# Gathered rows as pairs of f16 parts, and a router two groups further behind its norms

### Which function is being tuned?

```python
edge_index = jnp.stack([src, dst])
xn = _layernorm(x, axis=-1)
x = x + gnn(xn, edge_index, ...) + mix(xn[None], ...)[0]
x = x + ffn(_layernorm(x, axis=-1)[None], ...)[0]

def gnn(x, edge_index, W, b, gamma, beta):
    deg = segment_sum(ones, dst);  dinv = rsqrt(deg)
    h = x @ W.T
    out = segment_sum((dinv[src] * dinv[dst])[:, None] * h[src], dst) + b
    return relu(layer_norm(out, gamma, beta))
```

### Which lines change?

The table in HBM keeps its size, but each f32 number becomes two f16 numbers, the high part of 256 times the row and the rest. ScalarE makes the high parts and VectorE the low parts of each chunk of five tiles before it is stored. The one-hot matrices become f16, and each of the eight f32 products of a group becomes two f16 products, one for each part; the factor 1/256 goes into the masks with which the window is added. The router of a chunk is run two groups later than before (chunk 3 one group later; the last two as before).

```diff
-    ROUTED = {26: 0, 34: 1, 40: 2, 48: 3, 51: 4, 53: 5}
+    ROUTED = {28: 0, 36: 1, 42: 2, 49: 3, 51: 4, 53: 5}
...
-        hot = [room(GT // 2 * P).rearrange("p (j n) -> p j n", j=GT // 2) for _ in range(2)]
+        hot = [room(GT // 4 * P).bitcast(F16).rearrange("p (j n) -> p j n", j=GT // 2) for _ in range(2)]
...
-        ring = room(SLOTS * GT * D).rearrange("p (s c) -> p s c", s=SLOTS * GT)
+        ring_all = room(SLOTS * GT * D)
+        ring = ring_all.rearrange("p (s c) -> p s c", s=SLOTS * GT)
+        ring_pair = ring_all.bitcast(F16).rearrange("p (s h c) -> p s h c", s=SLOTS * GT, h=2)
+        table_pair = ring_pair[:, 0:T, :, :]
...
             for c in range(NC):
-                sp.wait_ge((table_ready, table_ready_act)[c % 2], c // 2 + 1)
+                sp.wait_ge(table_ready, c + 1)
                 sp.dma_start(table[c * CHUNK * P:(c + 1) * CHUNK * P, :].rearrange("(t p) d -> p t d", p=P),
-                             acc[:, c * CHUNK:(c + 1) * CHUNK, :]).then_inc(table_stored, 16)
+                             ring[:, c * CHUNK:(c + 1) * CHUNK, :]).then_inc(table_stored, 16)
...
-            for c in range(1, NC, 2):
+
+            def scale_rows(c):
                 for t in range(c * CHUNK, (c + 1) * CHUNK):
                     ins = s.activation(acc[:, t, :], xn[:, t, :], ACT.Copy, scale=dinv[:, t:t + 1])
-                ins.then_inc(table_ready_act, 1)
+                ins.then_inc(rows_scaled_act, 1)
+
+            def high_rows(c):
+                act.wait_ge((rows_scaled, rows_scaled_act)[c % 2], c // 2 + 1)
+                a = slice(c * CHUNK, (c + 1) * CHUNK)
+                s.activation(table_pair[:, a, 0, :], acc[:, a, :], ACT.Copy, scale=UP).then_inc(rows_high, 1)
+
+            scale_rows(1)
+            high_rows(0)
+            high_rows(1)
+            scale_rows(3)
+            for c in range(2, NC):
+                high_rows(c)
...
                     for j in range(half):
-                        ins = mm(bank[g_ % 2][:, 0:D], hot[h][:, j, :], ring[:, g_ % SLOTS * GT + (h * half + j), :],
-                                 start=(h == 0 and j == 0), stop=(h == 1 and j == half - 1))
+                        for part in range(2):
+                            ins = mm(bank[g_ % 2][:, 0:D], hot[h][:, j, :], ring_pair[:, g_ % SLOTS * GT + (h * half + j), part, :],
+                                     start=(h == 0 and j == 0 and part == 0), stop=(h == 1 and j == half - 1 and part == 1))
...
-            for c in range(0, NC, 2):
+
+            def scale_rows(c):
                 a = slice(c * CHUNK, (c + 1) * CHUNK)
                 v.tensor_tensor(acc[:, a, :], xn[:, a, :], dinv[:, a].unsqueeze(2).to_broadcast([P, CHUNK, D]),
-                                ALU.mult).then_inc(table_ready, 1)
+                                ALU.mult).then_inc(rows_scaled, 1)
+
+            def low_rows(c):
+                dve.wait_ge(rows_high, c + 1)
+                a = slice(c * CHUNK, (c + 1) * CHUNK)
+                v.scalar_tensor_tensor(table_pair[:, a, 1, :], acc[:, a, :], UP, table_pair[:, a, 0, :],
+                                       ALU.mult, ALU.subtract).then_inc(table_ready, 1)
+
+            for c in range(0, NC, 2):
+                scale_rows(c)
+            for c in range(NC):
+                low_rows(c)
...
-            step(v.tensor_scalar(mhi[:, :], mlo[:, :], -1.0, 1.0, ALU.mult, ALU.add))
+            step(v.tensor_scalar(mhi[:, :], mlo[:, :], -1.0 / UP, 1.0 / UP, ALU.mult, ALU.add))
+            step(v.tensor_scalar(mlo[:, :], mlo[:, :], 1.0 / UP, None, ALU.mult))
```

More of the change, by code:

```diff
@@ L376, in gps_layer @@
         table_ready = sem("table_ready")
-        table_ready_act = sem("table_ready_act")
+        rows_scaled = sem("rows_scaled")
+        rows_scaled_act = sem("rows_scaled_act")
+        rows_high = sem("rows_high")
         dinv_ready = sem("dinv_ready")
@@ L865, in _ @@
                         for j in range(GT):
-                            ins = mm(bank[0][:, 0:D], hot[j // (GT // 2)][:, j % (GT // 2), :], ring[:, j, :],
-                                     start=(j == 0), stop=(j == GT - 1))
+                            for part in range(2):
+                                ins = mm(bank[0][:, 0:D], hot[j // (GT // 2)][:, j % (GT // 2), :], ring_pair[:, j, part, :],
+                                         start=(j == 0 and part == 0), stop=(j == GT - 1 and part == 1))
                         ins.then_inc(wide_summed, 1)
@@ L1280, in _ @@
                         held(dve, passed, wide_summed, n + 2)
-                        v.tensor_tensor(acc[:, b, :], acc[:, b, :], bank[0][:, 0:D], ALU.add).then_inc(wide_added, 1)
+                        v.scalar_tensor_tensor(acc[:, b, :], bank[0][:, 0:D], 1.0 / UP, acc[:, b, :], ALU.mult, ALU.add).then_inc(wide_added, 1)
                         held(dve, passed, wide_added, n + 2)
```

### What did one profiled run look like?

The page is one execution under the profiler, slowest core; times in us unless marked ns, Lnnn a source line. Parts: engine busy times, 40 slices in busy tenths (PEclk is TensorE's granted clock), DMA queues, the critical chain, the costliest instruction groups (busy, mean ns, idle before and its releaser), DMA issues.

```text
span 1231.0 us, 25528 instructions
## 1 busy us (share of the span) xinstructions
PE 952.5 (77%) x7703; PEld 786.8 (64%) x7704; DVE 655.9 (53%) x1693; ACT 381.4 (31%) x971; POOL 578.0 (47%) x539
## 2 busy tenths in 40 slices
PE   5886656689978599699599553259999999999993
PEld 5875535467766488577487443147777777777782
DVE  5862344346564746735744544955555555555551
ACT  1320232122232423322411211024454444545451
POOL 0007777667777767736447500023334334333321
PEclk9997867779988789879789685569999999999997
DMA  8135866667667433423325405012223233332324
GB/s 210 52 108 154 296 197 222 229 210 234 206 207 268 149 93 119 139 69 109 120 70 208 152 25 227 0 39 51 58 51 58 57 55 60 54 61 53 58 39 129
DMA packets 91193, 150.76 MB, mean 122 GB/s; under 512 B 25190, under 2 KB 65213, under 8 KB 91070
## 3 DMA queue, kind: packets, MB, share of 16 engines
q0 software_dynamic: 30720, 69.24, 22.3%
q1 hardware_dynamic: 59808, 80.30, 20.1%
q10 hardware_dynamic: 606, 0.45, 0.2%
HBM read 115.87 MB, written 37.28 MB: 124 GB/s over the span
## 4 chain that ended last, share of the span: by engine, by line
PE 65%; DVE 15%; issue 6%; ACT 6%; DMA 5%; POOL 1%; DVEq 0%; POOLq 0%; SPq 0%; ACTq 0%
PE bank L1072 15%; PE bank L879 14%; PE bank L1084 12%; PE bank L968 4%; PE bank L958 3%; PE bank L937 2%; PE bank L988 2%; DMA wall<-in_L_ffn_W 2%; PE bank L826 2%; PE bank L1012 2%; PE bank L1053 2%; DMA xtile<-in_x 1%; PE bank L938 1%; PE bank L969 1%; PE bank L1013 1%
## 5 line engine op out<-in xcount | busy, mean ns | idle before, releaser
L595 POOL DMA_INDIRECT wall<-h_table,wall x416 | 427.3, 1027 | 205.4 <-issue 147.6
L1072 PE MATMUL bank<-acc,wall 128*128 128x128 f16 x2688 | 340.4, 224 | 0.2
L1084 PE MATMUL bank<-wall,acc 128*128 x1344 | 322.0, 275 | 2.8 <-DVE acc L1612 2.2
L1072 PEld LDWEIGHTS bank<-acc,wall 128*128 x2688 | 223.7, 98 | 45.3 <-issue 1.3
L879 PE MATMUL bank<-wall 128*128 128x256 f32 x832 | 212.1, 413 | 16.0 <-DMA wall<-h_table,wall 12.9
L879 PEld LDWEIGHTS bank<-wall 128*128 128x128 f32 x832 | 170.0, 209 | 48.9 <-DMA wall<-h_table,wall 13.0
L612 POOL DMA_INDIRECT y_sum<-acc,dest_i x56 | 89.4, 1597 | 228.8 <-DVE acc L1621 150.3
L796 ACT ACTIVATE acc<-bank,acc 128x128 f32<-128x128 f32 x448 | 121.6, 382 | 181.0 <-PE bank L1072 181.0
L1299 DVE SCALAR_TENSOR_TENSOR acc<-bank,mhi,acc 128x256 f32 x52 | 25.1, 483 | 239.6 <-PE bank L879 218.5
L1084 PEld LDWEIGHTS bank<-wall,acc 128*128 128x128 f16 x1344 | 130.1, 97 | 7.8 <-issue 3.3
L605 POOL DMA_INDIRECT xn<-x_rows,take_i x56 | 58.9, 1053 | 138.9 <-DVE take_i L1583 123.3
(11 more groups left out here) (293 smaller groups left out, 1213.3 us busy)
## 6 DMA issues: line engine op xcount, KB each, us to landing
wall<-in_L_ffn_W SPq DMA_DIRECT2D x32, 512.0 KB, 6.4
w_pair<-wall SPq DMA_DIRECT2D x32, 512.0 KB, 3.7
wall<-w_pair SPq DMA_DIRECT2D x16, 1024.0 KB, 11.2
acc<-in_L_ffn_b SPq DMA_DIRECT2D x56, 128.0 KB, 3.1
wall<-h_table,wall POOLq DMA_INDIRECT x416
h_table<-acc SPq DMA_DIRECT2D x5, 640.0 KB, 5.9
out_x<-y_sum SPq DMA_DIRECT2D x1, 3125.0 KB, 12.2
xtile<-in_x SPq DMA_DIRECT2D x24, 128.0 KB
```

The costliest lines, as they stand in the source:

```text
L595: g.indirect_dma_start(ring[:, g_ % SLOTS * GT + j, :], None, table, bass.IndirectOffsetOnAxis(ap=src_i[:, e:e + 1].bitcast(U32), axis=0)) ...
L1072: ins = mm(bank[2 * a + m // 4][:, m % 4 * P:(m % 4 + 1) * P], pairs[:, e, k, wh, m * P:(m + 1) * P], xeT[a][xh][:, k * P:(k + 1) * P], st ...
L1084: ins = mm(bank[4 + a][:, 0:D], h_pair[a][xh][:, m * P:(m + 1) * P], pairs[:, e, K + m * D // BLK, wh, m * D % BLK:m * D % BLK + D], start ...
```

### What were the times without the change?

| | |
|---|---|
| median of 3 runs | 1232.59 us (1229.65 to 1232.62) |
| the profiled execution | 1232.96 us, span 1231.0 us |
| PE busy | 952.5 us (77%) |
| PEld busy | 786.8 us (64%) |
| DVE busy | 655.9 us (53%) |
| ACT busy | 381.4 us (31%) |
| POOL busy | 578.0 us (47%) |

### What was expected?

Gathers were taken to bound the first half, TensorE the second; 85 to 95 us of TensorE time exceeded the 76 us gathers allow, about 10 us of waits stay, so 66 us won: 1166 us, between 1146 and 1198.

### Did it help?

New time over old: 0.9564, so faster.

| | before | after |
|---|---|---|
| median | 1231.46 us (1229.65 to 1232.62, 4 runs) | 1178.74 us (1172.32 to 1180.64, 4 runs) |
| profiled execution | 1232.96 us, span 1231.0 us | 1172.32 us, span 1170.4 us |
| PE busy | 952.5 us | 873.6 us |
| DVE busy | 655.9 us | 663.5 us |
| ACT busy | 381.4 us | 386.0 us |

The ratio is 0.9564 (95% interval 0.9524 to 0.9604): 52.7 us less. The profiled execution of the changed kernel is the fastest of its four, so the difference of the two spans (60.6 us) is some 8 us larger than that of the medians.

The account below looks back on a forecast made before the run.

Parts of the forecast that it names:

- A pair of f16 products costs half of one f32 product: Group products on TensorE: f32 takes 4.08 us a group, the 16 f16 products 2.0 us, so 2.1 us less a group.
- 108 us less of busy time: TensorE's group products: 2.1 us less in each of 52 groups, 108 us in all.
- its 54 us: Part of the 108 us of shorter products, some 54 us, that falls into the 26 groups of the second half.
- The gathers start 4 us later: Table building: scaling, conversions and subtractions overlap the stores, so the first gather and everything after it come 4 us later.
- The first half belongs to the gathers, so nothing is won there: Edge stage, first half: the gathers' cadence, 10.6 us a group of eight, sets the pace; a faster TensorE gains nothing.
- The gathers allow at most 76 us to be won: Edge stage: gathers that never wait end near 645 us, the last product 5 instead of 27 us later; at most 76 us.
- forecast 645: End of the gathers if they never wait: 699 - 58 + 4 = 645 us.
- not 5 us: End of the edge stage: the last product follows the last gather by 5 instead of 27 us.
- The router's new place is worth 30 to 40 us: Router asked for two groups later: 10 us less TensorE idle time for each of three or four chunks, 30 to 40 us.
- The forecast's case for a slower kernel: Second half: if waits belong to VectorE's and ScalarE's norm chains, not TensorE, about 1240 us; chance of slower 0.06.

### Why the prediction held in its time, and where its steps missed

The main cause of the 52.7 us is the cost of the group products. With the f16 parts and products alone, and the router where it was, the kernel took 1185.53 us, 45.5 us less than before. With the router moved alone, and f32 products, it took 1217.01 us, 14.0 us less; on top of the f16 products the move is worth 6.8 us (1185.53 to 1178.74).

**A pair of f16 products costs half of one f32 product: right.** At a granted clock of 1.00 a group of eight gathers took TensorE 3.46 us in f32 and 1.75 us in f16, read from the chain of work that ended last, which the profile follows back from the last instruction. These are the lines for a group before and one after (start us, us, instruction):

```profile
275.06 3.46 PE bank L879 x16
```

```profile
264.52 1.75 PE bank L899 x16
```

Eight f32 products in 3.46 us are 432 ns each, sixteen f16 products in 1.75 us are 109 ns each: four to one, and two f16 products are needed for one of f32. The Trainium skill says, in "FP8 and Floating Point Precision", section "TensorE Precision Notes", that true FP32 takes four passes through the array; the trace's ratio of 4.0 agrees. The predicted 108 us less of busy time were 81.3 us: the forecast gave a group 2.0 us, close to the 1.92 us that the timeline shows at the full clock, while 130.8 us for 52 groups are 2.5 us each. Some groups run behind a wait at the lower clock. In the stretch from 404.2 to 408.0 us, behind a wait of 7.43 us, the granted clock was 0.50 (1.2 GHz) and a group took 3.57 us; from 446 to 470 us it was 1.00 (2.4 GHz) and a group took 1.92 us. In the trace of the products alone 16.6 us were won ahead of the first norm (VectorE's first statistics instruction on the first chunk, at group 25) and 35.2 us behind it; the forecast put all of its 54 us behind it.

**The gathers start 4 us later: right.** The first gather begins at 95.2 instead of 91.7 us.

**The first half belongs to the gathers, so nothing is won there: wrong.** The first norm began at 387.68 instead of 404.17 us, 16.5 us earlier in spite of the later start, and with the products alone at 387.56 us; with the router alone at 403.49 us. Before the change no gather held the products up in that half: they waited for one only once, 12.9 us ahead of the first group, and the chain of work that ended last has no gather between the first group and the first norm. After the change they waited ten times, 42.3 us in all, and the chain runs through gathers from 279.67 us to 373.39 us. What ended VectorE's longest wait shortly ahead of the norm before was a load of a residual tile. VectorE's timeline (start us, us, instruction, idle before and its releaser) has before and after:

```profile
388.00 0.42 DVE L1378 TENSOR_TENSOR xn<-xn,xtile 128x256 f32<-128x256 f32 x1 [10.08 <-DMA xtile<-in_x]
```

```profile
374.03 0.43 DVE L1411 TENSOR_TENSOR xn<-xn,xtile 128x256 f32<-128x256 f32 x1 [4.33 <-DMA xtile<-in_x]
```

This load is issued behind six weight loads in SyncE's queue, and these were issued at 362.57 us before and at 348.54 us after, because the loop over groups reached their step earlier. So in the kernel before the gathers did not set the pace of the first half (9.4 of the 57.8 us that they waited for products lay ahead of 393 us, too); a GpSimd that issues without waiting, with up to four groups of lead, does not show that its gathers set the pace. With the shorter products the gathers do: with seven instead of eight gathers a group the first norm began 10.1 us earlier still, at 377.54 us.

**The gathers allow at most 76 us to be won: not the bound that held.** They end at 650.2 us (forecast 645) and wait 0.9 us instead of 57.8, as forecast, but behind the first norm they limit nothing: with seven gathers the distances between the norms were 85.0, 78.3 and 77.7 us, with eight 85.0, 78.0 and 77.6 us. The last product began 14.6 us behind the last gather, not 5 us. What limits there is the chain through TensorE and the norms: with half of the products left out, the same distances were 80.3, 73.8 and 75.3 us, 11.2 us less together. The gathers' bound is there, but further down: in that run they set the pace up to the fourth norm, and it took 1163.74 us, 67 us less than the kernel before.

**The router's new place is worth 30 to 40 us: mis-sized, 14.0 us alone and 6.8 us on top of the products.** Most of the wait moved and did not go. Before, TensorE waited 54.5 us for the rows and copies of the four routers that the change moves, and 3.0 us for VectorE's one-hot matrices; with the router moved alone it waited 1.4 us and 44.0 us, so 12.1 us went. After the whole change one norm looks like this in the timeline (start us, us, instruction, idle before):

```profile
403.44 1.28 DVE L1323 TENSOR_TENSOR wall<-wall,iota_f 128x512 f16<-128x512 f32 x2
...
404.27 3.57 PE L899 MATMUL bank<-wall 128*128 128x256 f16 x16 [7.43 <-DVE wall L1323]
...
422.08 1.09 PE L1026 MATMUL bank<-ident,x2s 128*128 128x128 f32 x8
...
430.98 3.59 PE L899 MATMUL bank<-wall 128*128 128x256 f16 x16
```

VectorE is in the norm from 387.68 us and makes the next one-hots only at 403.44 us. TensorE gets group 27 at 404.27 us, 14.2 us earlier than with the f16 products and the router in its old place (418.50 us), but behind group 28 it pays the router's own 8.9 us (422.08 to 430.98), and group 30 begins at 440.15 instead of 441.30 us. Most of the wait that was counted as won would have been spent waiting for VectorE anyway, and the router's own work remained. The spans of the whole change and of the products alone differ by 8.7 us: only 1.6 us of it lie between the first and the fourth norm (240.6 against 242.2 us), 6.8 us between the fourth norm and the routing's exponential (74.2 against 81.0 us). In that last stretch TensorE stood still for about as long in both (40.3 and 39.6 us), but with the whole change it was busy for 34.0 us at a mean granted clock of 0.65, without the move for 41.4 us at 0.58.

**The forecast's case for a slower kernel, that the waits are those of VectorE and ScalarE in the norms,** was half right. These waits are there (42.3 us for the one-hots after the change), but the products lie in the same chain between them, and shortening them shortened the chain.

That the sum came out near, 66 us forecast and 52.7 measured, is in part luck. The 16.5 us ahead of the first norm were not in it, the router's place was counted two to six times too large, and the limit that cut the sum to 76 us was not the one that held. What stays open is how the chain behind the first norm divides into VectorE's norm, ScalarE's part and TensorE's lower clock; only the products, the router's place and the gathers were varied.

### What carries over to other kernels?

When an engine waits at a point where another engine is busy with a long block, moving that wait's consumer later wins only until the next thing that the busy engine owes; look in the program of the busy engine for what stands behind the block (here the one-hots behind the norm) before counting the wait as won. A producer that issues without pause is not shown to be the limit while its ring has slots of lead: ask how often its consumer waited for it (here once before the change, ten times after). Where f32 products dominate, splitting their operand into two f16 parts halved their TensorE time at the full clock here (3.46 to 1.75 us a group); it needs the other operand to be exact in f16, as a one-hot is.

### What did the runs show of the hardware that was not expected?

The f16 one-hot costs VectorE what the f32 one cost: 684 ns against 682 ns for 128x512 from f32 operands. The weight loads of the group products became shorter as well. The views by line, of before and of after (ns min/median/max):

```profile
L879 PEld LDWEIGHTS bank<-wall x832: 186/190/338, 103.5 to 726.3; 128*128 128x128 f32 x167
```

```profile
L899 PEld LDWEIGHTS bank<-wall x832: 95/98/181, 107.0 to 664.7; 128*128 128x128 f16 x167
```

Their number is the same, 832, since an f32 product appears as two loads and two matmuls and a pair of f16 products too; each takes 98 instead of 190 ns in the median.
